# An LSTM by sweeps: fp16 differences fed back in the fine steps, fp16 gates in the coarse ones, the general path moved to the front

**Profiler page.** How to read it: one execution, slowest core, us unless ns; L and a number is a source line. 1 busy time by engine, 2 the same in 40 slices (tenths; PEclk the granted TensorE clock), 3 DMA queues, 4 the chain that set the end, 5 groups by cost and what they waited for, 6 DMA issues and landing times.

```text
span 176.3 us, 6628 instructions; the slowest of 8 cores (171.6 to 176.3 us)
## 1 busy us (share of the span) xinstructions
PE 153.0 (87%) x2573; PEld 127.1 (72%) x2574; DVE 121.7 (69%) x617; ACT 95.4 (54%) x428; POOL 28.9 (16%) x70
## 2 busy tenths in 40 slices
PE   6957499899999999998999999999999999999900
PEld 2425256577777777997898898988888988989800
DVE  1159949998998787788667667667666676676670
ACT  3027438787777776564644645545546445455420
POOL 1235310000000000101111111011132232322310
PEclk9999659999999999999999999999999999999995
DMA  4996000000000000000000000000000101001110
GB/s 70 230 198 225 8 4 4 0 4 0 4 0 6 0 0 6 4 0 6 4 0 4 4 2 4 4 2 4 6 0 4 63 6 59 6 4 59 33 30 11
DMA packets 2483, 4.73 MB, mean 27 GB/s; under 512 B 528, under 2 KB 1040, under 8 KB 2448
## 3 DMA queue, kind: packets, MB, share of 16 engines
q1 hardware_dynamic: 2448, 4.27, 9.3%
HBM read 3.22 MB, written 1.05 MB: 24 GB/s over the span
## 4 chain that ended last, share of the span: by engine, by line
PE 44%; DVE 35%; ACT 7%; DMA 6%; issue 4%; SPq 0%; DVEq 0%
PE psum L544 24%; PE psum L473 14%; DVE prod L747 8%; DVE c L753 8%; DVE prod L742 7%; DMA wx_raw<-Wx 6%; ACT sig_if L433 6%; DVE h_hi L720 4%; PE psum L536 3%; DVE x_lo L637 3%; PE psum L466 2%; DVE w_max_of L668 1%; ACT tanh_c L442 1%; PE psum L497 1%; DVE xw_coarse L632 1%
## 5 line engine op out<-in xcount | busy, mean ns | idle before, releaser
L544 PE MATMUL psum<-h_hi,wh_hi 128*128 128x64 f16 x880 | 56.6, 194 | 6.9 <-DVE h_hi L720 6.8
L433 ACT ACTIVATE sig_if<-psum 128x128 f32<-128x128 f32 x110 | 30.8, 281 | 44.2 <-PE psum L544 43.9
L544 PEld LDWEIGHTS psum<-h_hi,wh_hi 128*128 128x128 f16 x880 | 41.5, 98 | 12.4 <-DVE h_hi L720 12.2
L544 PE MATMUL psum<-h_hi,wh_lo 128*128 128x64 f16 x576 | 46.3, 192 | 0.0
L742 DVE TENSOR_TENSOR prod<-sig_if,c 128x64 f32<-128x64 f32 x110 | 24.7, 225 | 27.6 <-ACT sig_if L433 27.6
L544 PE MATMUL psum<-h_lo,wh_hi 128*128 128x64 f16 x576 | 36.4, 194 | 0.3 <-DVE h_lo L729 0.2
L442 ACT ACTIVATE tanh_c<-c 128x64 f32<-128x64 f32 x110 | 26.1, 254 | 15.8 <-DVE c L753 7.5
L356 POOL TENSOR_TENSOR h_f<-sig_o,tanh_c 128x64 f32<-128x64 f32 x37 | 13.3, 361 | 117.6 <-ACT tanh_c L442 117.6
L544 PEld LDWEIGHTS psum<-h_hi,wh_lo 128*128 128x128 f16 x576 | 31.5, 97 | 0.0
L536 PE MATMUL psum<-xw_hi,eye_scaled 128*128 128x192 f32 (+1 forms) x108 | 29.8, 310 | 0.0
L720 DVE SCALAR_TENSOR_TENSOR h_hi<-sig_o,tanh_c 128x64 f16<-128x64 f32 x108 | 23.0, 227 | 9.5 <-ACT tanh_c L442 9.5
(11 more groups left out here) (80 smaller groups left out, 162.1 us busy)
## 6 DMA issues: line engine op xcount, KB each, us to landing
wx_raw<-Wx SPq DMA_DIRECT2D x2, 512.0 KB, 8.6
x_sb<-x SPq DMA_DIRECT2D x2, 512.0 KB, 8.6
wh_raw<-Wh SPq DMA_DIRECT2D x4, 256.0 KB, 10.2
y<-y_sb SPq DMA_DIRECT2D x3, 256.0 KB, 2.5
y<-y_sb SPq DMA_DIRECT2D x1, 128.0 KB, 2.5
y<-y_sb SPq DMA_DIRECT2D x2, 64.0 KB, 1.7
eye_sb<-eye SPq DMA_DIRECT2D x1, 64.0 KB, 9.5
bias_sb<-bias SPq DMA_DIRECT2D x1, 4.0 KB, 10.6
```

The source lines that it names most:

```text
L433: nc.scalar.activation(sig_if[:, m].rearrange("p f c -> p (f c)"), gate_psum(m)[:, 0:2 * COLS], ACT.Sigmoid, scale=unscale).then_inc(s_sig ...
L544: done = nc.tensor.matmul(gate_psum(bank)[:, at * COLS:(at + 1) * COLS], weights[:, k, r], state[:, k, start:start + COLS], start=False, s ...
```

**Timings so far.**

| what | value |
|---|---|
| time, median of 3 runs (lowest to highest) | 176.52 us (175.92 to 176.93) |
| profiled execution: its time; span of its slowest core | 178.69 us; 176.3 us |
| busy, share of the span: PE, weight load, DVE, ACT, POOL | 87%, 72%, 69%, 54%, 16% |
| chain that ended last, by engine | PE 44%, DVE 35%, ACT 7%, DMA 6%, issue 4% |
| 64-column recurrent matmul, recorded length of one | 194 ns |
| first load issued by SyncE | 0.73 us |
| last recorded operation of a compute engine, the verdict's copy (DVE) | 170.97 us, 0.15 us long |

**Reference program.**

```python
xW = jnp.einsum('ntd,dg->ntg', x, Wx) + b        # 32 x 256 steps x 256 -> 1024 gates
def step(carry, xw_t):
    prev_h, prev_c = carry
    a = xw_t + prev_h @ Wh
    i = sigmoid(a[:, :H]); f = sigmoid(a[:, H:2*H]); o = sigmoid(a[:, 2*H:3*H]); g = tanh(a[:, 3*H:])
    next_c = f * prev_c + i * g
    next_h = o * jnp.tanh(next_c)
    return (next_h, next_c), next_h
_, hs = jax.lax.scan(step, (h0, 0), xW)
return x + hs                                    # all in float32
```

**Patch.** A fine step whose predecessor is fine (a DELTA step, 35 of 36; the first is DIRECT) multiplies the h of the last sweep at the same place, kept in fp16 as `h_hat`, by `wh_hi` and `wh_lo` behind the injection, that is before its own h is there. Then it multiplies only the fp16 difference `delta = h*2^14 - h_hat` by `wh_hi`. VectorE computes h in fp32 and then the difference; ScalarE renews `h_hat` a step later; `h_lo` and GpSimd's product of h go. In coarse steps the gates and `i*g` (and `o`, `tanh(c)` where a coarse or the DIRECT step follows) are written in fp16. The comparison at the end also asks that the differences were small. The general path is placed at the front of each engine's program, behind a jump; on TensorE the jump stands behind 8 of the 28 warm-up matmuls, on ScalarE behind the table load, on VectorE behind two memsets, on SyncE and GpSimd first.

```diff
@@ tensor: inject(s), for each bank, behind the projection
+                    if s.kind == DELTA_STEP:
+                        for k in range(BLOCKS):
+                            for weights in (wh_hi, wh_lo):
+                                gates(s, bank, k, weights, h_hat[:, (s.place - 1) % SEG_LEN])
...
+            def recur(s, bank, k):
+
+                if s.kind == DELTA_STEP:
+                    return gates(s, bank, k, wh_hi, delta[:, (s.place - 1) % SEG_LEN])
+                done = gates(s, bank, k, wh_hi, h_hat[:, (s.place - 1) % SEG_LEN])
+                return done if s.coarse else gates(s, bank, k, wh_lo, h_hat[:, (s.place - 1) % SEG_LEN])
...
+                    pe.wait_ge(s_hi[0], t)
+                    recur(s, IFG0, 0)
+                    recur(s, IFG1, 0)
+                    pe.wait_ge(s_hi[1], t)
+                    recur(s, IFG0, 1).then_inc(s_ifg[0], 1)
+                    recur(s, IFG1, 1).then_inc(s_ifg[1], 1)
+                    recur(s, O, 0)
+                    recur(s, O, 1).then_inc(s_o, 1)
...
             pe.wait_ge(s_ones, 1)
+            keep_warm(WARM_ENTRY)
+            with general_path(pe, "pe"):
+                inject(REST[0])
+                run_general(REST)
+
             keep_warm(WARM_UP)
@@ vector
+            def full_h(s, m):
+
+                dve.wait_ge(s_tanh_c[m], s.t + 1)
+                nc.vector.tensor_tensor(h_f32[s.sweep % 2][:, s.place, m], sig_o[:, m], tanh_c[:, m], ALU.mult).then_inc(s_h[m], 1)
...
+            def delta_h(s, m):
+
+                dve.wait_ge(s_h[m], s.h_count)
+                nc.vector.scalar_tensor_tensor(own(delta[:, s.place], m), h_f32[s.sweep % 2][:, s.place, m], H_SCALE,
+                                               own(h_hat[:, s.place], m), ALU.mult, ALU.subtract).then_inc(s_hi[m], 1)
...
                     forget(0)
                     enter(0)
                     forget(1)
-                    if s.coarse:
-                        enter(1)
-                        next_c(0)
-                    else:
-                        next_c(0)
-                        enter(1)
+                    enter(1)
+                    next_c(0)
                     next_c(1)
...
+                    if s.fresh:
+                        fresh_h(s, 0)
+                        fresh_h(s, 1)
+                    else:
+                        full_h(s, 0)
+                        full_h(s, 1)
+                        if s.hat_needed:
+                            dve.wait_ge(s_hat, s.hat_needed)
+                        delta_h(s, 0)
+                        delta_h(s, 1)
+                    if s.last and (s.place % DELTA_CHUNK == DELTA_CHUNK - 1 or s.place == SEG_LEN - 2):
+                        largest_delta(s)
@@ every engine, at the end, instead of an If around the general path
+        def leave_if_agreed(engine, name):
+
             engine.wait_ge(s_verdict, 1)
-            agreeing = engine.value_load(verdict[0:1, 0:1], min_val=0, max_val=P)
-            return engine.If(agreeing < P)
+            agreeing = engine.alloc_register("agreeing")
+            engine.reg_load(agreeing, verdict[0:1, 0:1])
+            engine.br_lt(agreeing, P, on_true="general_" + name, on_false="agreed_" + name)
+            nc.switch_bb("agreed_" + name, parent=opened[name])
```

More of the change, by code:

```diff
@@ L13 @@
-from contextlib import ExitStack
+from contextlib import ExitStack, contextmanager
 import concourse.bass as bass
@@ L46 @@
 BANK = 512
-WARM_UP = 28
+WARM_ENTRY = 8
+WARM_UP = 20
 BRIDGE = (3, 8)
@@ L55, with __init__ @@
 TOLERANCE = 2.0 ** -19
+DELTA_LIMIT = 2.0 ** -10 * H_SCALE
+DELTA_CHUNK = 4
+DELTA_CHUNKS = SEG_LEN // DELTA_CHUNK
 PLAN = [(HALF, SEG_LEN), (0, 3 * SEG_LEN // 4), (0, 0), (0, 0)]
 GENERAL = [(0, 0)] * SEGMENTS
+COARSE_STEP, DIRECT_STEP, DELTA_STEP, GENERAL_STEP = range(4)
 class Step:
-    def __init__(self, t, sweep, place, coarse, opens, last):
+    def __init__(self, t, sweep, place, kind, opens, last):
         self.t, self.sweep, self.place = t, sweep, place
-        self.coarse = coarse
+        self.kind = kind
+        self.coarse = kind == COARSE_STEP
@@ L69, in __init__ @@
         self.opens = opens
-        self.fine = not coarse
         self.last = last
-def steps_of(plan, t0, sweep0):
-    flat = [(n, place) for n, (first, _) in enumerate(plan) for place in range(first, SEG_LEN)]
-    steps = [Step(t0 + at, sweep0 + n, place, place < plan[n][1], place == plan[n][0] and sweep0 + n > 0, n == len(plan) - 1)
-             for at, (n, place) in enumerate(flat)]
+        self.fresh = False
+        self.h_count = 0
+        self.hat_count = 0
+        self.hat_needed = 0
@@ new lines, in steps_of @@
+def steps_of(plan, t0, sweep0, general):
+    flat = [(n, place) for n, (first, _) in enumerate(plan) for place in range(first, SEG_LEN)]
+    steps = []
+    for at, (n, place) in enumerate(flat):
+        kind = GENERAL_STEP if general else COARSE_STEP if place < plan[n][1] else DELTA_STEP
+        if kind == DELTA_STEP and steps[-1].coarse:
+            kind = DIRECT_STEP
+        steps.append(Step(t0 + at, sweep0 + n, place, kind, place == plan[n][0] and sweep0 + n > 0, n == len(plan) - 1))
@@ L78, in steps_of @@
     for step, after in zip(steps, steps[1:]):
-        step.fine = step.fine or not after.coarse
+        step.fresh = after.kind in (COARSE_STEP, DIRECT_STEP)
     return steps
-MAIN = steps_of(PLAN, 0, 0)
-REST = steps_of(GENERAL, len(MAIN), len(PLAN))
-FIRST_FINE = next(s.t for s in MAIN if s.fine)
+MAIN = steps_of(PLAN, 0, 0, False)
+REST = steps_of(GENERAL, len(MAIN), len(PLAN), True)
+LAST_SWEEP = len(PLAN) - 1
+EXACT = [s for s in MAIN + REST if not s.fresh]
+for number, s in enumerate(EXACT):
+    s.h_count = number + 1
@@ L88 @@
+HATS = [s for s in MAIN if not s.fresh and s.sweep < LAST_SWEEP]
+for number, s in enumerate(HATS):
+    s.hat_count = number + 1
+for s in MAIN:
+    s.hat_needed = max([u.hat_count for u in HATS if u.place == s.place and u.sweep < s.sweep], default=0)
 FULL_FROM = {next(s.t for s in MAIN if not s.coarse): REGIONS,
              next(s.t for s in MAIN if not s.coarse and s.place < HALF): 2 * REGIONS}
-LAST_SWEEP = len(PLAN) - 1
 WLO_PIECES = 8
@@ L248, in lstm_residual, with cell, hidden, agrees_of @@
         N_STORES = len(STORE_ENDS)
+        def cell(s):
+            return (sig_if_16, tanh_g_16) if s.coarse and s.t else (sig_if, tanh_g)
+        def hidden(s):
+            return (sig_o_16, tanh_c_16) if s.fresh and s.t else (sig_o, tanh_c)
         def own(tile, m):
             return tile[:, m, ROWS:ROWS + COLS]
+        def agrees_of(part):
+            size = BLOCKS * (COLS - ROWS)
+            return agrees[:, part * size:(part + 1) * size].rearrange("p (m c) -> p m c", m=BLOCKS)
         def gate_psum(bank):
@@ L284, in gate_blocks, with general_path, store_all @@
             return slice(part * REGIONS // 2, (part + 1) * REGIONS // 2)
-        def if_disagree(engine):
+        opened = {}
+        @contextmanager
+        def general_path(engine, name):
+            opened[name] = nc.cur_bb
+            engine.br("main_" + name)
+            with nc.body("general_" + name, valid_engines=[engine.engine]):
+                yield
+                engine.br("agreed_" + name)
+            nc.switch_bb("main_" + name)
+        def leave_if_agreed(engine, name):
             engine.wait_ge(s_verdict, 1)
-            agreeing = engine.value_load(verdict[0:1, 0:1], min_val=0, max_val=P)
-            return engine.If(agreeing < P)
+            agreeing = engine.alloc_register("agreeing")
+            engine.reg_load(agreeing, verdict[0:1, 0:1])
+            engine.br_lt(agreeing, P, on_true="general_" + name, on_false="agreed_" + name)
+            nc.switch_bb("agreed_" + name, parent=opened[name])
         @block.sync
         def _(sp):
+            def store_all(y_before, stores_before):
+                start = 0
+                for end in STORE_ENDS:
+                    sp.wait_ge(s_y, y_before + end)
+                    sp.dma_start(out[:, start:end], y_sb[:, start:end]).then_inc(s_stored, 16)
+                    start = end
+                sp.wait_ge(s_stored, 16 * (stores_before + N_STORES))
+            with general_path(sp, "sp"):
+                store_all(SEG_LEN, N_STORES)
             sp.dma_start(wx_raw[:, 0], Wx[:, 0]).then_inc(s_wx[0], 16)
@@ L304, in _ @@
             sp.dma_start(x_sb[:, places(0)], x[:, places(0)]).then_inc(s_x[0], 16)
[L306 to L312, removed]
             store_all(0, 0)
-            with if_disagree(sp):
-                store_all(SEG_LEN, N_STORES)
+            leave_if_agreed(sp, "sp")
             sp.nop()
@@ L321, in _, with run @@
         def _(pool):
+            def run(steps):
+                for s in steps:
+                    h_of = h_f32[s.sweep % 2][:, s.place]
+                    if s.last:
+                        pool.wait_ge(s_h[0], s.h_count)
+                        pool.wait_ge(s_h[1], s.h_count)
```

(159 more changed lines are left out.)

149 lines of the change are left out of this document (51 added, 98 removed).

**Outcome.** Faster: a run takes 0.53% less time than it did.

The changed kernel takes 175.99 us (median of 20 runs) against 177.0 us (20 runs of the kernel before): ratio 0.9947, 95% interval 0.9927 to 0.9966. It is half a per cent faster. The slowest core's span in the profile fell from 176.3 to 174.8 us, the median core's from 172.95 to 172.9 us. All ratios compare fast runs alone, as some executions fall into a second, slower state (one of the ten runs of the new recurrence alone, at 195.02 us, and one of the 13 runs of the kernel before that the experiments are compared with, at 179.25 us).

A forecast was written before the change was run, and what follows sets the result against it. PE was taken to become the limit of the fine loop. Sum: 176.5 - 1.8 (fine steps) - 0.3 (direct step) - 0.3 (coarse steps) - 2 (end) + 1 (front) + 0.3 (comparison) = 173.4 us, range 170 to 177 us.

The forecast's parts named there:

- The fine loop: Fine steps: PE becomes the limit, loop 2.61 us instead of 2.66 us, 35 steps gain about 1.8 us.
- VectorE's path: Fine step, h in fp32 and then the difference: the loop by VectorE would be about 2.45 us.
- The end: After the verdict's copy, 5.2 us: going past the general path lies in them, 2 us taken as saved.
- The front: Jump ahead of SyncE's first load: no row gives a price, estimated to cost 1 us.
- The direct step: The one DIRECT fine step: gains 0.3 us.
- the coarse steps: Coarse steps: those with projection products are bound by PE; fp16 gates gain perhaps 0.3 us in the first few.
- the comparison: Larger comparison at the end of the kernel: adds 0.3 us.
- the other side: Whole kernel: jump delays loads some 3 us, end gives nothing, loop stays 2.66 us; 178.5 us; slower had chance 0.16.

**Why the prediction was right in direction and wrong in size.**

The forecast was 173.4 us, a gain of 1.8%; measured were 175.99 us, a gain of 0.5%. The main cause of the measured outcome is that two large effects cancel. Moving the general path to the front is worth 3.9 us when done alone (173.52 us against 177.37 us, ratio 0.976), and the new recurrence with its fp16 gates costs 2.1 us when done alone (179.51 us, ratio 1.013). The sum of the two, 1.7 us of gain, is near the 1.0 us measured; the intervals of the ratios allow the difference. That the direction came out right is in part luck: the fine loop lost where a gain was forecast, and with an end that gave only the 2 us forecast, instead of 3.75 us, the kernel would by this sum have been slower than before.

**The fine loop: right mechanism, mis-sized term, wrong sign of the gain.** This is the step that failed. The forecast said that the first sigmoid would come early, that PE would become the limit because injection and old-h matmuls stand behind the read of the PSUM bank with the step's gates, and that the loop would be 2.61 us instead of 2.66 us, a gain of 1.8 us over 35 steps. The first two came so. The loop is 2.73 us in 14 of the DELTA steps (a sweep goes over places 0 to 15; these are 13 and 14 of the second sweep and 0 to 11 of the third) and 2.79 us in 20 (from place 12 of the third sweep on, and one between the sweeps), and the fine stage takes 3.4 us more (94.5 to 97.9 us, medians of the cores). The parts of the loop, as forecast and as measured in one step of each kind:

| part of the loop, us | forecast | a step of 2.73 us (third sweep) | a step of 2.79 us (last sweep) |
|---|---|---|---|
| first recurrent matmul to the sigmoid | 0.47 | 0.47 | 0.46 |
| sigmoid to the injection | 0.45 | 0.45 | 0.54 |
| injection | 0.76 | 0.84 | 0.84 |
| 32 matmuls on the old h | 0.93 | 0.97 | 0.95 |
| loop | 2.61 | 2.73 | 2.79 |

The mis-sized term is that of injection and old-h matmuls: 1.69 us forecast, 1.81 us and 1.79 us measured, by itself enough to turn the gain into a loss. Its injection was read from a step in which the six matmuls stand together, with a guessed 0.09 us for the last. Now old-h matmuls stand between the three banks, and the last bank's two matmuls take 0.26 to 0.27 us where 0.17 us was assumed. A second term was put at nothing: in the last sweep the injection starts 0.15 us after tanh_g ends (141.88 to 142.03 us), in the third sweep 0.06 us (103.10 to 103.16 us), and 0.05 us in the kernel before. PE stands still ahead of it in both sweeps (0.28 us and 0.37 us idle), so the standstill alone does not make the difference. The late starts come in just the steps in which the program has PE wait for something more ahead of the injection, most often for `h_hat`; no run takes out that wait alone, so this cause is argued from where the steps change, and not shown. A loop that is a sum on one engine has no slack to take up such tenths: 0.12 us or 0.18 us in a step turned a forecast gain of 0.05 us into a loss of 0.07 us or 0.13 us.

Behind it stands where the work was moved from. Before, 27 of the 48 recurrent matmuls stood ahead of the first sigmoid (the forecast counted 30), and the other 21 ran while ScalarE worked on the first gates, so the injection followed the read of the bank without a gap. After, 9 stand ahead and only 7 are left for that time, PE stands still for 0.28 to 0.37 us, and the 32 old-h matmuls come after it. With a second set of three PSUM banks for the gates of every other step of the last two sweeps, so that the injection need not wait for the read, the same matmuls make a loop of 2.45 to 2.51 us and the kernel takes 167.28 us (ratio to before 0.943). That shows PE's order of work around the wait for the bank to be what made the loop long, and not VectorE's longer path.

**VectorE's path** through h and the difference was forecast at about 2.45 us. Two kernels in which PE has slack show it, the one with a second set of gate banks and one in which the `wh_lo` products of the old h are left out: 2.45 us in the steps up to place 11 of the third sweep, as forecast, and 2.50 to 2.51 us behind them, where VectorE too has a further wait for `h_hat`.

**The end** was forecast to give 2 us; it gives 3.75 us (5.15 to 1.4 us). The direction was right and the size too small. With the general path at the end, SyncE's queue waits 3.4 to 3.7 us for TensorE's sequencer at the last meeting of the engines; with it at the front, 0.2 us in the changed kernel, and 0.2 to 0.4 us when the path alone is moved. The Trainium skill, "Runtime: NRT & Kernel Launch", section "Instruction fetch mechanics", says that a taken branch out of the part of the program that is already fetched makes the engine wait for a fetch. The traces agree in that such waits appear where the jump over the long general path stands, at the end or at the front; they do not show the fetch itself.

**The front** was forecast to cost 1 us by delaying the loads, a price for which no row stood. Step 1 begins 1.05 us later in the median core of the profiled executions, but the loads are the smaller part of it: SyncE's first load is issued at 0.87 us instead of 0.73 us, and VectorE can convert the last weights of the projection 0.4 us later in the median core (from 10.6 us instead of 10.2 us). TensorE pays more. In the slowest core of the changed kernel (timeline of PE at the front):

```profile
1.45 3.30 PE L539 MATMUL psum<-ones 128*128 128x512 bf16 x8 [1.45 <-DVE ones L724]
...
9.31 7.06 PE L539 MATMUL psum<-ones 128*128 128x512 bf16 x20 [4.56 <-issue]
...
16.02 4.03 PE L546 MATMUL psum<-x_hi,wx_hi 128*128 128x512 f32 x16
```

PE issues nothing for 4.56 us at the jump, and the 20 warm-up matmuls behind it hold the first products back to 16.02 us, although the operands are there by 12.0 us (the last conversion of the weights starts at 11.39 us and takes 0.63 us). In the median core the products start 4.0 us later than before (13.9 against 9.9 us), of which step 1 sees 1.05 us. The rest is hidden, because PE had to wait there before too: before, it stood still for 1.5 to 2.9 us on the 8 cores until VectorE had the largest weights (row_pow), and for at most 0.9 us after. Over all runs compared, the mean of the cores' spans (173.4 us before, 172.6 us after), less the stages behind the front, leaves an estimate of 0.4 to 0.5 us; how it is shared between the loads and TensorE stays open. That the cost of one execution came out as forecast is luck; most of the way to it was another.

**The direct step, the coarse steps and the comparison** were forecast at -0.3, -0.3 and +0.3 us. The coarse stage gained 0.3 us (46.2 to 45.9 us). The comparison cost nothing (3.7 us from the last gate sigmoid to the verdict, before and after). The first fine step (DIRECT) was to give 0.3 us. From the sigmoid of the last coarse step to that of the DIRECT step it does (3.20 us instead of 3.46 us), but the next interval, with the 32 old-h matmuls of the first DELTA step in it, is 3.52 us instead of 3.17 us, so nothing is gained. The last step's gain of 0.7 us was left out of the sum: it has the early sigmoid, and no injection behind it.

The forecast's sum for the other side is off: its terms (3 us for the loads, nothing at the end, the loop as before, the rest as forecast) add up to 179.2 us, not 178.5 us. The runs bore out none of the three, and the kernel came out faster than before.

**What to carry to other kernels.**

When work is taken off the start of a loop, ask what it hid and where it goes: here it left the time in which another engine was busy, and came behind a wait for that same engine. A buffer that is written for the next step while the last one is still being read (here PSUM banks that had been free since the projections ended) decides whether such work is hidden at all: the new recurrence took 97.9 us for the 35 fine steps with one set of gate banks and 88.8 us with two, against 94.5 us for the old one. Code that hardly ever runs cost its jump at either place here, some 3.5 us of TensorE at the end and a stop of 2.5 to 4.6 us of TensorE at the front. At the front most of that was hidden, because PE had waited there before too: the move alone gained 3.9 us. When such a loop is priced, its waits have to be counted step by step as well: here 20 of the 34 DELTA steps up to the last injection had a further wait, and were 0.06 us longer.

**What the runs showed of the hardware that was not expected.**

A jump over a long stretch of program stops an engine for microseconds: PE issues nothing for 2.5 to 4.6 us on the 8 cores of the changed kernel, and for 0.9 to 4.3 us in the three other kernels with the general path at the front, while SyncE's jump over a short stretch moves its first load by only 0.14 us. On the slowest core of the changed kernel the clock falls as well. Stretches of the slowest core of the changed kernel (busy us by engine, granted clock, DMA share, GB/s):

```profile
1.45:4.75 3.30, 3.29 (x8) 1.03 (x8) 0.00 (x0) 0.76 (x2) 1.71 (x2) 1.00 0.65 114
4.75:9.30 4.55, 0.00 (x0) 0.00 (x0) 0.69 (x1) 0.00 (x0) 1.44 (x1) 0.83 0.94 235
9.30:14.40 5.10, 5.09 (x12) 1.79 (x13) 3.45 (x4) 1.27 (x2) 3.14 (x2) 0.50 0.96 196
14.40:16.00 1.60, 1.60 (x9) 0.75 (x8) 1.60 (x3) 0.00 (x0) 0.22 (x1) 0.95 0.93 332
```

PE's last warm-up matmul ahead of the stop ends at 4.75 us. Behind the standstill the granted clock is 0.50 (1.2 of 2.4 GHz) for 5.1 us, in which 12 warm-up matmuls run at 0.42 us each; then it is back at 0.95, and eight run in 1.60 us. The 8 ahead of the stop had taken 0.41 us each too, although the row gives 1.00 there, so the stop takes away a full rate that this core had hardly reached. The length of the stop does not say how slow the matmuls behind it are. On the core with the earliest products PE stood still for 2.47 us and the warm-up matmuls behind it took 4.26 us instead of 7.06 us; on another it stood still for 2.53 us and they took 7.20 us, at a granted clock that the profile gives as 1.00. What decides between the two stays open. The Trainium skill, "TensorE: Matmul & The Clock Gate", section "What's actually happening", names two clocks, 1.2 GHz for an idle engine and 2.4 GHz for a busy one. The 0.50 after the standstill agrees with that.

The fine loop showed two small prices. Of the two 128-column injection matmuls of the last bank, in fp32, the second starts 0.14 to 0.15 us after the first where fp16 matmuls stand ahead of them; in the kernel before, with fp32 matmuls ahead, it was 0.08 us (143.95 to 144.03 us). And where PE had a further wait ahead of the injection, for a value that had been there for a sweep, the injection started 0.15 us behind the end of tanh_g instead of 0.06 us.
